# Four moves in a stage plan: the bias turn, fc2's second half, tile 2's x2 turn, and the front of tile 2

## The edit

The transpose of the bias rows on TensorE moves behind the twelve matmuls of `x1_feat`. The transposed second half of fc2 goes into the accumulator's banks (area 3) instead of a pair area; the areas of the stages after it are dealt out anew. Tile 2's x2 is no longer transposed by TensorE into PSUM: sixteen transfers within SBUF move its 32x32 blocks (eight issued by SyncE, eight by GpSimd), and two VectorE transposes turn the blocks into `merged`, as tile 3's already was, all of whose sixteen transfers SyncE issues. Tile 2's front starts in round 12 instead of 14, and its x2 turn stays in round 22; tile 3's front starts in round 25 instead of 24, and its x2 turn stays in round 38. The load of tile 2's x is issued after `wo_0`'s; that of tile 3's x waits for tile 2's x2 to be turned. The expert weights of batch 1 come in 8 transfers instead of 32, and the LoRA stages of batch 1 are six rounds later.

```diff
-            ("h1_lo", 0), ("l0", 0), ("l1b", 0), ("w_plain", fc1_0), ("w_hi", fc1_0), ("bias", 0), ("x1_feat", 0),
-            ("stats", 0), ("centre", 0), ("diag", 0), ("ln_out", 0), ("w_lo", fc1_0), ("x2_hi", 0), ("x_in", 1),
+            ("h1_lo", 0), ("l0", 0), ("l1b", 0), ("w_plain", fc1_0), ("w_hi", fc1_0), ("x1_feat", 0),
+            ("stats", 0), ("centre", 0), ("diag", 0), ("bias", 0), ("ln_out", 0), ("w_lo", fc1_0), ("x2_hi", 0), ("x_in", 1),
...
-    for batch, at in ((0, (5, 4, 6, 6, 8)), (1, (27, 27, 28, 29, 30))):
+    for batch, at in ((0, (5, 4, 6, 6, 8)), (1, (33, 33, 34, 35, 36))):
...
-    put_front(2, 14)
-    put_front(3, 24, 14)
+    put_front(2, 12, 10)
+    put_front(3, 25, 13)
...
-BY_BLOCKS = {("x_in", 2), ("x_in", 3), ("out", 0), ("out", 1), ("out", 2), ("ln_out", 3), ("x3_turn", 3)}
+BY_BLOCKS = {("x_in", 2), ("x_in", 3), ("out", 0), ("out", 1), ("out", 2), ("ln_out", 2), ("ln_out", 3), ("x3_turn", 3)}
...
-        area = PROLOGUE_AREA[stage] if at < FIRST_UP else min((0, 1), key=lambda a: last[a][1])
+        if at < FIRST_UP:
+            area = PROLOGUE_AREA[stage]
+        elif stage == ("w_plain", (0, "fc2_1")):
+            area = 3
+        else:
+            area = min((0, 1), key=lambda a: last[a][1])
...
# SyncE: load_x
-                sp.wait_ge(pair_full, PAIR_NO[("ln_out", t - 2)] + 1)
+                if t == 2:
+                    sp.wait_ge(pair_full, PAIR_NO[("ln_out", 0)] + 1)
+                else:
+                    sp.wait_ge(x2_turned, K)
...
# SyncE: load_expert_blocks
-                for k in range(CHUNKS):
+                for n in range((D - SHARED) // BLOCK):
                     for a in range(QUARTERS):
-                        sp.dma_start(parts[a * BLOCK:(a + 1) * BLOCK, k], source[k, a]).then_inc(blocks_loaded[1], 16)
+                        rows = own[n * BLOCK:(n + 1) * BLOCK, :].rearrange("r (j a c) -> a r j c", a=QUARTERS, c=BLOCK)
+                        sp.dma_start(parts[a * BLOCK:(a + 1) * BLOCK, :, n], rows[a]).then_inc(blocks_loaded[1], 16)
...
# SyncE: its walk of the plan
-            for piece in ("wo_0", "wi_1", "wo_1"):
+            load_piece(PIECE_NO[(0, "wo_0")])
+            load_x(2)
+            for piece in ("wi_1", "wo_1"):
                 load_piece(PIECE_NO[(0, piece)])
...
                     load_expert_blocks(1)
+                elif stage == ("x_in", 3):
                     load_lora(1)
-                elif name == "ln_out" and arg + 2 < TILES:
-                    load_x(arg + 2)
+                elif stage == ("ln_out", 2):
+                    load_x(3)
+                elif stage == ("x2_tok", 2):
+                    sp.wait_ge(x2_tok_full, BLK * arg)
+                    for a in range(QUARTERS // 2):
+                        for q in range(QUARTERS):
+                            sp.dma_start(feature_block(arg, a, q), token_block(x_tok[:, arg % 2], q, a)).then_inc(x2_moved, 16)
...
# VectorE
-                elif stage == ("ln_out", 3):
-                    dve.wait_ge(x2_moved, MOVES)
+                elif stage in BY_BLOCKS and name == "ln_out":
+                    dve.wait_ge(x2_moved_pool, MOVES // 2)
+                    dve.wait_ge(x2_moved, MOVES // 2 + MOVES * (arg - 2))
+                    if arg == 3:
+                        dve.wait_ge(x2_full, K * arg)
                     dve.wait_ge(merged_hi, MERGED.index((0, "wo_1")) + 1)
                     dve.wait_ge(merged_lo, MERGED.index((0, "wo_1")) + 1)
                     for k in range(K):
...
# GpSimd
+                if (name, arg) == ("x2_tok", 2):
+                    pool.wait_ge(x2_tok_full, BLK * arg)
+                    for a in range(QUARTERS // 2, QUARTERS):
+                        for q in range(QUARTERS):
+                            pool.dma_start(feature_block(arg, a, q), token_block(x_tok[:, arg % 2], q, a)).then_inc(x2_moved_pool, 16)
```

More of the change, by code:

```diff
@@ L329, in build @@
         out_copied = sem("out_copied")
-        x2_moved, x2_turned = sem("x2_moved"), sem("x2_turned")
+        x2_moved, x2_moved_pool, x2_turned = sem("x2_moved"), sem("x2_moved_pool"), sem("x2_turned")
         x3_turned, x3_moved = sem("x3_turned"), sem("x3_moved")
@@ L419, in build @@
         w0_blocks, ex_blocks = (raw[:, SLOT[(1, "w0")], n * K * D:(n + 1) * K * D] for n in (1, 0))
-        BLOCK_LOADS = {"w0": 16 * K * QUARTERS, "fc2_1": 16 * CHUNKS * QUARTERS}
+        BLOCK_LOADS = {"w0": 16 * K * QUARTERS, "fc2_1": 16 * QUARTERS * (D - SHARED) // BLOCK}
         def x_turned(t, k):
@@ L645, in load_expert_blocks @@
                 sp.wait_ge(pair_full, PAIR_NO[("w_fold", b)] + 1)
-                source = ex_w[bass.ds(expert[b], 1)].rearrange("a (b r) (k a2 c) -> k a2 r (a b) c", r=BLOCK, k=CHUNKS, c=BLOCK)
-                parts = ex_blocks.rearrange("p (k b c) -> p k b c", k=CHUNKS, c=BLOCK)
-                for k in range(CHUNKS):
+                own = ex_w[bass.ds(expert[b], 1)].rearrange("a p h -> (a p) h")
+                parts = ex_blocks.rearrange("p (j n c) -> p j n c", j=CHUNKS, c=BLOCK)
+                for n in range((D - SHARED) // BLOCK):
                     for a in range(QUARTERS):
-                        sp.dma_start(parts[a * BLOCK:(a + 1) * BLOCK, k], source[k, a]).then_inc(blocks_loaded[1], 16)
+                        rows = own[n * BLOCK:(n + 1) * BLOCK, :].rearrange("r (j a c) -> a r j c", a=QUARTERS, c=BLOCK)
+                        sp.dma_start(parts[a * BLOCK:(a + 1) * BLOCK, :, n], rows[a]).then_inc(blocks_loaded[1], 16)
             def load_lora(b):
@@ L1114, in _ @@
                         if ("ln_out", arg) in BY_BLOCKS:
-                            act.wait_ge(x2_turned, k + 1)
+                            act.wait_ge(x2_turned, K * (arg - 2) + k + 1)
                         else:
@@ L1429, in _ @@
             for name, arg in PLAN:
-                if name == "diag":
+                if (name, arg) == ("x2_tok", 2):
[3 more added lines that the diff above has]
+                            pool.dma_start(feature_block(arg, a, q), token_block(x_tok[:, arg % 2], q, a)).then_inc(x2_moved_pool, 16)
+                elif name == "diag":
                     rows = fc1_w[HALF:F, :].rearrange("(b r) (k a c) -> k a r b c", r=BLOCK, k=K, c=BLOCK)
```

## The program it belongs to

```python
# x: (2, 1024, 256); per batch one expert index for each layer
x = x + (x @ W0[subj].T + b0[subj])                               # L0
h = relu(x @ W1[lang] + b1[lang])
x = x + (layernorm(x + h @ W2[lang] + b2[lang]) * gamma[lang] + beta[lang])   # L1
h = gelu(x @ fc1_w.T + fc1_b)                                     # L2, 256 -> 1024
x = x + concat(h @ fc2_w.T + fc2_b, h @ experts_w[exp].T + experts_b[exp])    # 192 + 64 columns
wi_, wo_ = wi + 2 * (common and expert LoRA), wo + 2 * (common and expert LoRA)   # as the kernel folds it
x = x + relu(x @ wi_.T) @ wo_.T                                   # L3, 256 -> 1024 -> 256
```

## Baseline

| | us |
|---|---|
| time, median of 3 | 232.61 (232.24 to 232.66) |
| the profiled execution's own time | 232.02 |
| its span in the trace | 230.3 |
| PE busy (share of the span) | 223.4 (97%) |
| VectorE (DVE) busy | 143.6 (62%) |
| ScalarE (ACT) busy | 110.1 (48%) |
| GpSimd (POOL) busy | 39.4 (17%) |
| share of PE in the chain that ended last | 83% |

### Its profile

How to read it: one execution, slowest core, us unless ns; L and a number is a source line. 1 busy time by engine, 2 the same in 40 slices (tenths; PEclk the granted TensorE clock), 3 DMA queues, 4 the chain that set the end, 5 groups by cost and what they waited for, 6 DMA issues and landing times.

```text
span 230.3 us, 3355 instructions
## 1 busy us (share of the span) xinstructions
PE 223.4 (97%) x1118; PEld 185.7 (81%) x1118; DVE 143.6 (62%) x237; ACT 110.1 (48%) x180; POOL 39.4 (17%) x43
## 2 busy tenths in 40 slices
PE   7899999999999999999999999999999999999993
PEld 7788798878888897788898878788888888889893
DVE  1666779998749849976679945354644493225222
ACT  3446875696556465238485523264466352222220
POOL 2929002212004440500001000000044431000000
PEclk9999999999999999999999999999999999999999
DMA  4499773436457211451050023000500002304102
GB/s 137 110 319 152 96 113 102 70 62 101 70 81 115 42 16 18 73 75 26 3 91 1 0 34 50 11 0 0 85 9 0 0 0 43 46 6 68 26 0 91
DMA packets 73031, 13.49 MB, mean 59 GB/s; under 512 B 69022, under 2 KB 72438, under 8 KB 73014
## 3 DMA queue, kind: packets, MB, share of 16 engines
q1 hardware_dynamic: 72006, 12.21, 30.5%
q0 software_dynamic: 480, 0.53, 1.5%
q10 hardware_dynamic: 528, 0.52, 0.8%
HBM read 10.11 MB, written 2.10 MB: 53 GB/s over the span
## 4 chain that ended last, share of the span: by engine, by line
PE 83%; DVE 4%; DMA 4%; issue 3%; ACT 2%; POOL 1%; POOLq 1%; DVEq 0%; SPq 0%
PE hid_ps L749 12%; PE hid_ps L751 12%; PE hid_ps L750 12%; PE acc L749 11%; PE acc L750 11%; PE acc L751 11%; DMA bias_raw<-in_L_cond_experts_b_dram 3%; PE acc L971 1%; PE acc L970 1%; PE acc L969 1%; DMA idx<-in_itok_B_dram 1%; PE pairs L754 1%; PE pairs L866 1%; PE pairs L865 1%; PE pairs L867 1%
## 5 line engine op out<-in xcount | busy, mean ns | idle before, releaser
L1163 ACT ACTIVATE hid_hi<-hid_ps 128x512 fp32r<-128x512 f32 x32 | 19.1, 597 | 56.2 <-PE hid_ps L751 56.2
L1359 DVE SCALAR_TENSOR_TENSOR hid_lo<-hid_ps,hid_hi 128x512 fp32r<-128x512 f32 x32 | 21.9, 686 | 31.7 <-ACT hid_hi L1163 31.7
L1158 ACT ACTIVATE hid_hi<-hid_ps,bias 128x512 fp32r<-128x512 f32 x32 | 22.1, 689 | 34.0 <-PE hid_ps L751 33.8
L1177 DVE TENSOR_TENSOR hid_lo<-hid,hid_hi 128x512 fp32r<-128x512 f32 x32 | 22.2, 694 | 12.1 <-ACT hid L1161 12.0
L749 PE MATMUL hid_ps<-res_hi,wi_hi 128*128 128x512 f32 x64 | 25.6, 400 | 0.3 <-DVE hid_lo L1359 0.2
L749 PE MATMUL acc<-hid_hi,fc_hi 128*128 128x512 f32 x64 | 25.6, 400 | 0.0
L749 PE MATMUL hid_ps<-res_hi,fc_hi 128*128 128x512 f32 x64 | 25.6, 400 | 0.0
L751 PE MATMUL hid_ps<-res_hi,fc_lo 128*128 128x512 f32 x64 | 25.4, 396 | 0.0
L750 PE MATMUL acc<-hid_lo,fc_hi 128*128 128x512 f32 x64 | 25.4, 396 | 0.0
L751 PE MATMUL acc<-hid_hi,fc_lo 128*128 128x512 f32 x64 | 25.4, 396 | 0.0
L750 PE MATMUL hid_ps<-res_lo,fc_hi 128*128 128x512 f32 x64 | 25.3, 396 | 0.0
(11 more groups left out here) (197 smaller groups left out, 443.0 us busy)
## 6 DMA issues: line engine op xcount, KB each, us to landing
out_dram<-out_tok SPq DMA_DIRECT2D x24, 64.0 KB, 2.0
raw<-in_L_cond_fc_w_dram SPq DMA_DIRECT2D x2, 512.0 KB, 6.8
raw<-in_L_cond_wi_dram SPq DMA_DIRECT2D x16, 64.0 KB, 2.3
raw<-in_L_cond_wo_dram SPq DMA_DIRECT2D x32, 32.0 KB, 2.0
x_tok<-in_x_dram SPq DMA_DIRECT2D x16, 64.0 KB, 2.3
x_tok<-x_tok SPq DMA_DIRECT2D x32, 32.0 KB, 2.0
x_tok<-in_x_dram ACTq DMA_DIRECT2D x1, 512.0 KB, 3.4
raw<-in_L_cond_weight_dram SPq DMA_DIRECT2D x2, 256.0 KB, 2.8
```

The costliest lines, as they stand in the source:

```text
L1158: fn(dst, hid_ps[:, arg % 2], ACT.Gelu, bias=bias_fc1(j)).then_inc(hid_hi_s, 1)
L1163: fn(dst, hid_ps[:, arg % 2], ACT.Relu).then_inc(hid_hi_s, 1)
L1177: return v.tensor_tensor(lo, whole, hi.bitcast(F32), ALU.subtract)
L1359: v.scalar_tensor_tensor(out=hid_lo[:, s], in0=hid_ps[:, arg % 2], scalar=0.0, in1=hid_hi[:, s].bitcast(F32), op0=ALU.max, op1=ALU.subtrac ...
```

## On the chip

The edit cost 1.8% of the run time.

| | before | after |
|---|---|---|
| time, median us | 232.24 (231.37 to 232.66) | 236.37 (236.07 to 236.57) |
| span in the trace, us | 230.3 | 234.6 |
| PE busy, us | 223.4 | 225.1 |
| VectorE busy, us | 143.6 | 147.0 |
| GpSimd busy, us | 39.4 | 44.3 |

The ratio of after to before is 1.0185, 95% interval 1.0164 to 1.0206: 1.9% slower, about 4.1 us. The forecast was 230.9 us, counted from 232.6, the median of three runs; six runs of the kernel before have 232.24.

What follows compares the result with a forecast made beforehand. TensorE, busy 97% of the span, was taken to bound the kernel. Gains of 0.5 (bias turn), 0.4 (free area) and 0.8 us (transposes) sum to 1.7: 232.6 - 1.7 = 230.9 us, range 230.4 to 232.0.

Steps and rivals of the forecast that it cites:

- The bias turn: Prologue: with the twelve x1_feat matmuls ahead of it, its transfer wait is covered and the normalisation's matmuls start 0.5 us sooner.
- The free PSUM area: Second round's first matmul of the front: a free area removes its 0.39 us wait for VectorE, winning 0.4 us.
- TensorE's eight transposes: Tile 2's x2 turn, from 99.49 to 100.28 us: taking the transposes out of TensorE's stream wins 0.8 us.
- Room on VectorE: Tile 2's x2 turn: VectorE has room for two more transposes, about 1.4 us, if the blocks have arrived.
- The long way of x2: Tile 2's x2 by block moves: tokens near 91.5, low parts near 102.4 for up 24; stall up to half a microsecond.
- The way to the other side: Front falls behind or moves and load hold VectorE; TensorE waits over 2.5 us, rounds 22 to 26: 233.3 us; slower, 0.07.

## Looking back

### Why the prediction was wrong

The main cause: tile 2's front, moved two rounds forward so that its x2 can travel by block moves, falls on rounds in which VectorE has no room, and in them VectorE is also held by GpSimd. The early front alone, put into the kernel before, made it 1.0171 times as long (235.57 us), with TensorE waiting 1.6 us for L2's residual `res` and 2.4 us for `hid_lo`, the low part of a hidden chunk. The changed kernel with tile 2's front and turn put back took 231.37 us, against 236.37 with them moved. Of these 5.0 us, 3.6 went when GpSimd's two long subtractions in those rounds were cut to a few elements, the rest of their results set to zero (232.75 us). The other 1.4 stayed, with TensorE waiting 1.5 us for a `hid_lo` behind VectorE's own work and 0.5 us for x2's low part behind the block moves.

**The bias turn: right, its size too small.** Moving the transpose of the bias rows behind the next twelve matmuls was to win 0.5 us, the idle time shown before it. With only the prologue's two changes (this one and fc2's second half in the accumulator's banks) the first round starts 0.82 us sooner and the kernel takes 231.17 us, ratio 0.9965. The idle time counts from the modelled end of the matmul before. The distance between starts is the better measure: from the start of fc1's eight transposes to that of the next large matmul it was 1.67 us (14.40 to 16.07) and is now 0.79, a difference of 0.88.

**The free PSUM area: the wait went, the gain did not last.** A free area for the second round's first matmul of the front was to win 0.4 us. The 0.39 us wait vanished, and round 2 starts 1.49 us sooner instead of 0.81. But round 4 starts only 0.82 sooner. In round 3 tile 1's L1 matmuls need `h_lo`, the low part of L1's hidden layer. It comes at the end of a chain on ScalarE and VectorE (fc1's second half turned, its high part, its low part, then `h_lo`), which moved by 0.82 us and no more. In its place stands a new wait of 0.44 us for `h_lo`. The term should have been zero.

**TensorE's eight transposes: the size right, but nothing of it reached the end.** Taking tile 2's eight transposes off TensorE was to win 0.8 us. From round 22 to round 23 the changed kernel gains 0.88. But one round later `up` 24, the first matmuls that need tile 2's x2, waited 0.39 us for its low part. So the moment at which x2 was ready set its start, and not what stood in TensorE's stream before it.

**Room on VectorE: the step that failed.** I gave VectorE two more transposes, 1.4 us, said that it has room for them, and put the readiness of tile 2's x2 two rounds sooner, at 91.5 us. The front itself is VectorE's work, and I did not lay it over what stands in those rounds. In the kernel before, VectorE is busy 7.42 of the 8 us from 92 to 100; the front there is spread over rounds 18 to 21, one piece in each (sum, statistics, centring, x2), and that just fits. Two rounds sooner the same pieces share rounds 16 to 19 with the turn of wo_1, the merge of wi_1, L2's residual, its low part, and the merge of wo_1. VectorE had no room for them there: in the changed kernel it is busy for the whole of the 3 us from 92.6 to 95.6, of which TensorE waits 1.8 for it, and x2's tokens were ready at 97.68, 6.2 us later than forecast.

Two things made this loss, and runs separate them in part:

- The amount and order of VectorE's work. With GpSimd's two subtractions cut to a few elements, TensorE still waited 1.5 us for a `hid_lo` that stands behind 4.1 us of other work. Putting the statistics one round later, behind the residual, did not help (235.8 us): the wait for the residual went, and one of 2.9 us for `hid_lo` came.
- The collisions with GpSimd. VectorE's addition on 128x4 elements took 2.24 us beside GpSimd's 128x1024 subtraction and 0.17 us without it; x2's last step took 3.20 us beside one and 1.66 without. Cutting the two subtractions to a few elements brought the kernel from 236.37 to 232.75 us (ratio to before 1.0007 instead of 1.0185). Moving only one of them by a round made it worse, 237.98 us: the centring then took 5.14 us. The Trainium skill gives a mechanism for it, in "SBUF — State Buffer", section "Who interferes with whom": GpSimd has no port pair of its own but shares VectorE's second one under an exclusive lock, and a VectorE instruction with two SBUF inputs, or a `tensor_scalar` in a two-port mode, waits while a GpSimd instruction that reads SBUF has it. The trace agrees: the addition, a `tensor_scalar` from SBUF to SBUF, ends 0.03 us after GpSimd's subtraction, while a `hid_lo` that reads PSUM ran in its usual 0.68 us in the midst of the other one. No run here shows the ports or the mode.

The trace of the kernel before had a small case of it already. The same addition took 0.88 us there and ended 0.02 us after a subtraction:

```profile
92.10 2.41 POOL L1427 TENSOR_TENSOR wo_lo<-merged,wo_hi 128x1024 fp32r<-128x1024 f32 x1 [7.35 <-ACT wo_hi L1147]
93.65 0.88 DVE L1286 TENSOR_SCALAR var_eps<-mv 128x4 f32<-128x4 f32 x1
```

The prediction counts GpSimd's times only for its issues of transfers, not for what its subtractions do to VectorE.

**The long way of x2: the size right, but no room left for a delay.** The prediction had 10.9 us from x2's tokens to the first matmul that needs it (91.5 to 102.4), and half a microsecond in its range for a stall. Measured are 10.35 us in the changed kernel and 10.47 with GpSimd's two subtractions cut. In the kernel before, the tokens were ready 5.7 us before that matmul, and it did not wait for them. So block moves alone need x2 some 4.7 us sooner, and with them every microsecond by which it comes too late reaches TensorE.

That bears on the clock. Behind the two waits TensorE had about 3.4 us at 1.2 GHz, which costs 1.53 us of matmul time, but this was probably not a loss of its own: even behind it, `up` 24 waited 0.4 us for x2's low part. Six executions of the changed kernel had mean granted clocks from 0.989 to 0.998 and spans from 234.4 to 234.9 us. An estimate from these: a stretch at half clock of about 5 us (0.011 x 234.8 x 2) instead of 1 changes the span by less than half a microsecond. This was not tried by a run.

**What the block moves cost is only worked out, as no run has them without the early front.** From round 14 to the last round the trace with the early front alone loses 3.96 us against the kernel before, with all its transposes still on TensorE, and the changed kernel loses 4.46, without eight of them. From VectorE's last addition to the end of the span it takes 0.6 us more on top (3.4 us against 2.7 in the kernel before). This stands in the four traces of kernels with tile 2's block moves and in none of the other four; why is open.

**The way to the other side** named in the prediction (the front falls behind, or moves and a late load hold VectorE, 233.3 us) had one half right, the front that falls behind. The large waits lie in rounds 18 to 20, not 22 to 26, and size and chance were too small. In TensorE's stream the losses add up: 1.57 + 1.80 (the two waits) + 1.53 (the clock) + 0.39 (the wait of `up` 24) = 5.3 us, less 0.81 (prologue) and 0.88 (transposes), is 3.6, and the last round starts 3.65 us later.

### What to carry to other kernels

Moving a block of stages forward moves all its work onto the rounds there. List, for each of those rounds, what the busiest helper engine does between two of its results that the bottleneck needs, with the durations of the rows; one more piece of 1.7 us in a round of 2.8 us can be a wait, even where the engine is 62% busy on the whole, as here. Lay GpSimd's long instructions over that list, and look at what VectorE's took beside them: here the 128x4 addition and those with two SBUF inputs (centring, x2's last step) lasted until GpSimd's ended or longer. Shifting one of the two by a round can just choose another victim. And where a wait on the bottleneck is removed, look for the next chain that ends near it before the gain is booked.

### What was not expected of the hardware

- A VectorE addition of four elements per partition lasted 2.24 us, thirteen times its 0.17, beside a GpSimd subtraction of 2.37 us that had begun 0.16 us before. With that subtraction a round later, or cut to four elements, it took 0.17.
- Two back-to-back GpSimd subtractions (89.69 to 94.56) stretched four VectorE instructions of 1.66 us in all to 5.14, until 95.6. The first of the four took 1.88 us and ended 0.3 us behind the end of the first subtraction, the second took 2.56 and ended 0.3 us behind the end of the second, and the last two ran in 0.47 each.
- TensorE's clock fell to 1.2 GHz after waits of 1.57 and 1.80 us with 4.4 us between them in one kernel, and after a single wait of 2.95 us in the one with the statistics a round later; it stayed at 2.4 GHz after the same 1.57 and 1.80 us in the kernel with the early front alone, and after a single wait of 1.54 us in the one with GpSimd's two subtractions cut.
- Eight 32-partition transfers within SBUF cost SyncE 0.65 us each to issue, 5.2 us, more than the 2.35 us that the last takes to land.
